# Shared maxima of two heads, x added by the store, and a layer norm on GpSimd

## The diff under test

The 256 columns of maxima of an even head go to the left half of the third bank and those of the following odd head to the right half. One reduction reads both after the odd head. The count of freed banks goes from six to five a pair of heads.

The load of x into SBUF and its addition on VectorE are gone. Instead a DMA copies x of one batch entry to the output in memory two bodies ahead, and the store, now issued by GpSimd, adds the gated product onto it.

The normalisation of the last layer norm moves from ScalarE (as scale and bias) to GpSimd (subtract mean, multiply by the reciprocal deviation), and the two GpSimd instructions that made the bias are gone. For the last batch entry, VectorE does this part.

```diff
@@ -839,6 +838,7 @@
     FILLS = 3
 
     MAX_PARTS = (((0, 3),), ((0, 2), (3 * P, 0)), ((0, 1),))
+    FREED = 5
 
     EXP_PARTS = (((0, 0),), ((0, 1), (3 * P, 3)), ((0, 2),))
...
@@ -868,14 +867,15 @@
     masked, pv_done, o_done = sem("masked"), sem("pv_done"), sem("o_done")
     ot_ready, rec_done, ot_done = sem("ot_ready"), sem("rec_done"), sem("ot_done")
     at_ready, at_done, op_ready, op_done = sem("at_ready"), sem("at_done"), sem("op_ready"), sem("op_done")
-    slot_copied, gathered, x_loaded = sem("slot_copied"), sem("gathered"), sem("xf_loaded")
+    slot_copied, gathered = sem("slot_copied"), sem("gathered")
+    x_copied = [sem(f"x_copied_{s}") for s in range(2)]
     out_stored = sem("out_stored")
 
-    fin_dve, fin_pool, fin_act = sem("fin_dve"), sem("fin_pool"), sem("fin_act")
-    D_MV, D_ALL = 2 * TT, 2 * TT + 4
-    F_EPS, F_RSTD, F_MEAN, F_SHIFT = range(1, 5)
-    F_AFFINE = ((5, 7), (6, 9), (8, 11), (10, 12))
-    F_ALL = F_SHIFT + 2 * TT
+    fin_dve, fin_pool = sem("fin_dve"), sem("fin_pool")
+    D_MV, D_ALL = 2 * TT, 2 * TT + 2
+    F_EPS, F_RSTD = range(1, 3)
+    F_NORM, F_GAMMA, F_BETA = (3, 4, 6, 9), (5, 7, 10, 12), (8, 11, 13, 14)
+    F_ALL = F_RSTD + 3 * TT
 
     def bodies(eng, body):
 
@@ -884,6 +884,11 @@
         for b in range(B + 2):
             body(b, **flags(b))
 
+    def freed(b, h, c):
+
+        pair, odd = divmod(NH * b + h, 2)
+        return FREED * pair + (FREED if c == 2 else 2 * odd + c + 1)
+
     def at(t, lag, b, cur, prev):
 
         u = t - lag
...
@@ -904,13 +909,18 @@
 
     def affine(eng, wait, m, t):
 
+        if t - LN_STEP in range(TT):
+            i = t - LN_STEP
+            wait(fin_pool, F_ALL * m + F_RSTD)
+            eng.tensor_scalar(x2[:, i, :], x2[:, i, :], fin_mv[:, i, 0:1], fin_r[:, i:i + 1],
+                              ALU.subtract, ALU.mult).then_inc(fin_pool, 1)
         if t - GAMMA_STEP in range(TT):
             i = t - GAMMA_STEP
-            wait(fin_act, TT * m + i + 1)
+            wait(fin_pool, F_ALL * m + F_NORM[i])
             eng.tensor_tensor(x2[:, i, :], x2[:, i, :], env["g1_row"], ALU.mult).then_inc(fin_pool, 1)
         if t - BETA_STEP in range(TT):
             i = t - BETA_STEP
-            wait(fin_pool, F_ALL * m + F_AFFINE[i][0])
+            wait(fin_pool, F_ALL * m + F_GAMMA[i])
             eng.tensor_tensor(x2[:, i, :], x2[:, i, :], env["be1_row"], ALU.add).then_inc(fin_pool, 1)
 
 
@@ -971,12 +981,9 @@
                         load_stack(sp, b + 1, (t - 3) // 2)
                     if t == 14 and nxt:
                         load_v(sp, b + 1)
-                    if t == 5 and prev2:
-                        at_least(sp, fin_dve, D_ALL * (b - 2))
-                        sp.dma_start(x_now[:], x_tiles[b - 2]).then_inc(x_loaded, 16)
-                    if t == 15 and prev2:
-                        sp.wait_ge(fin_dve, D_ALL * (b - 1))
-                        sp.dma_start(out_tiles[b - 2], out_sb[:]).then_inc(out_stored, 16)
+                    if t == 6 and cur:
+                        at_least(sp, x_copied[b % 2], 16 * (b // 2))
+                        sp.dma_start(env["out"][b], env["x"][b]).then_inc(x_copied[b % 2], 16)
 
             tokens_sync(sp)
             routing_sync(sp)
@@ -1016,7 +1023,10 @@
                     if h % 8 == 0 and c == 0:
                         for g in (2 * (h // 8), 2 * (h // 8) + 1):
                             pe.wait_ge(stack_in[b % 2][g], 5 * 16 * (b // 2 + 1))
-                    at_least(pe, max_free, FILLS * (NH * b + h) + c - 2)
+                    if (b, h) != (0, 0) and not (c == 2 and h % 2):
+                        pe.wait_ge(max_free, freed(b, h - 1, c))
+                    if c == 2 and h % 2:
+                        pe.wait_ge(max_ready, FILLS * (NH * b + h))
                 if then:
                     b_e, h_e = then
                     if h_e % 4 == 0 and c == 0:
@@ -1024,6 +1034,8 @@
                 for n in range(len(MAX_PARTS[c])):
                     if now:
                         col, i = MAX_PARTS[c][n]
+                        if c == 2:
+                            col = 2 * P * (h % 2)
                         scores_for_max(b, h, i, MAX_BANK + c, col)
                     if then:
                         if n == 0:
...
@@ -1146,12 +1158,6 @@
                 act.wait_ge(v_loaded, 16 * (b + 1))
                 at_least(act, pv_done, TT * (4 * b - 1) + j + 1)
                 a.activation(v_aug[:, j, :, 0:HD], v_next[:, j, :].rearrange("p (h d) -> p h d", d=HD), ACT.Copy).then_inc(vaug_done, 1)
-
-            def layernorm(m, i):
-
-                act.wait_ge(fin_pool, F_ALL * m + F_SHIFT)
-                a.activation(x2[:, i, :], x2[:, i, :], ACT.Identity, bias=fin_shift[:, i:i + 1],
-                             scale=fin_r[:, i:i + 1]).then_inc(fin_act, 1)
 
             def body(b, cur, prev, nxt, prev2):
                 for t in range(NH):
...
@@ -1181,6 +1185,12 @@
             v = nc.vector
 
             def maxima(b, h, c):
+                if c == 2:
+                    if h % 2:
+                        dve.wait_ge(max_ready, FILLS * (NH * b + h) + c + 1)
+                        v.tensor_reduce(mx[:, 1, h - 1:h + 1], psum[:, MAX_BANK + c, :].rearrange("p (a n) -> p a n", a=2),
+                                        axis=AX_X, op=ALU.max).then_inc(max_free, 1)
+                    return
                 dve.wait_ge(max_ready, FILLS * (NH * b + h) + c + 1)
                 for col, i in MAX_PARTS[c]:
                     last = v.tensor_reduce(mx[:, i, h:h + 1], psum[:, MAX_BANK + c, col:col + (i + 1) * P],
@@ -1189,7 +1199,7 @@
 
             def split_maxima(b, g):
 
-                dve.wait_ge(max_free, FILLS * (NH * b + 4 * g + 4))
+                dve.wait_ge(max_free, freed(b, 4 * g + 3, 2))
                 at_least(dve, mt_ready, 4 * b + g - 1)
                 m = mx[:, :, 4 * g:4 * g + 4]
                 parts = m_parts[:, g % 2]
@@ -1231,16 +1241,10 @@
 
                 pair = slice(2 * half, 2 * half + 2)
                 dve.wait_ge(gathered, 16 * TT * (m + 1))
-                dve.wait_ge(fin_pool, F_ALL * m + F_AFFINE[2 * half + 1][1])
-                v.scalar_tensor_tensor(out=gate[:, pair, :], in0=gate[:, pair, :], scalar=0.5, in1=x2[:, pair, :],
+                dve.wait_ge(fin_pool, F_ALL * m + F_BETA[2 * half + 1])
+                at_least(dve, out_stored, 16 * m)
+                v.scalar_tensor_tensor(out=out_sb[:, pair, :], in0=gate[:, pair, :], scalar=0.5, in1=x2[:, pair, :],
                                        op0=ALU.mult, op1=ALU.mult).then_inc(fin_dve, 1)
-
-            def add_x(m, half):
-                pair = slice(2 * half, 2 * half + 2)
-                dve.wait_ge(fin_dve, D_ALL * m + D_MV + half + 1)
-                dve.wait_ge(x_loaded, 16 * (m + 1))
-                at_least(dve, out_stored, 16 * m)
-                v.tensor_tensor(out_sb[:, pair, :], gate[:, pair, :], x_now[:, pair, :], ALU.add).then_inc(fin_dve, 1)
 
             def body(b, cur, prev, nxt, prev2):
                 for t in range(NH):
...
@@ -1303,12 +1305,14 @@
                 if t < TT:
                     pool.indirect_dma_start(gate[:, t, :], None, sorted_g,
                                             bass.IndirectOffsetOnAxis(ap=slot_now[:, t:t + 1], axis=0)).then_inc(gathered, 16)
+                if t == STORE_STEP:
+                    wait(fin_dve, D_ALL * (m + 1))
+                    wait(x_copied[m % 2], 16 * (m // 2 + 1))
+                    pool.dma_start(out_tiles[m], out_sb[:], accum_op=ALU.add).then_inc(out_stored, 16)
                 if t == FACTOR_STEP:
                     wait(fin_dve, D_ALL * m + D_MV)
                     after(F_EPS, g_.tensor_scalar(fin_r[:], fin_mv[:, :, 1], EPS, None, ALU.add))
-                    after(F_RSTD, g_.tensor_tensor(fin_r[:], fin_r[:], minus_half[:], ALU.pow))
-                    after(F_MEAN, g_.tensor_scalar(fin_shift[:], fin_mv[:, :, 0], -1.0, None, ALU.mult))
-                    g_.tensor_tensor(fin_shift[:], fin_shift[:], fin_r[:], ALU.mult).then_inc(fin_pool, 1)
+                    g_.tensor_tensor(fin_r[:], fin_r[:], minus_half[:], ALU.pow).then_inc(fin_pool, 1)
 
             def body(b, cur, prev, nxt, prev2):
                 for t in range(NH):
```

More of the change, by code:

```diff
@@ L82, in build @@
         v_all = nc.dram_tensor("v_all", [B, P, TT, D], F32).ap()
-        x_tiles = x.rearrange("b (t p) d -> b p t d", p=P)
         x_rows = x.rearrange("b (t p) d -> p (b t) d", p=P)
@@ L830, in attention @@
     MT = env["MT"]
-    split_qk, v_all, v_aug, unit, sorted_g, x_tiles, out_tiles = (
-        env[k] for k in ("split_qk", "v_all", "v_aug", "unit", "sorted_g", "x_tiles", "out_tiles"))
+    split_qk, v_all, v_aug, unit, sorted_g, out_tiles = (
+        env[k] for k in ("split_qk", "v_all", "v_aug", "unit", "sorted_g", "out_tiles"))
     ident_2, mask_2 = env["ident_2"], env["mask_2"]
@@ L852, in attention @@
     o_rec = sb("o_rec", [P, TT, 4])
```

(11 more changed lines are left out.)

## The computation

```python
xn = layernorm(x)                       # x: (8, 512, 256) float32
s  = attn(xn)                           # causal, 16 heads of 16
g  = silu(ffn(xn))                      # top-1 of 8 experts, then layer norm
out = x + s * g

def attn(xn):
    scores = q @ k.T / sqrt(16), masked causally
    proj = softmax(scores) @ v @ w_proj + b_proj
    y = proj + xn
    return (y - mean(y)) * rsqrt(var(y) + 1e-5) * ln_gamma + ln_beta
```

## The kernel as it stood

| What | Value |
|---|---|
| Time, median of 3 runs | 679.59 us (678.99 to 681.33) |
| The profiled execution's own time | 685.84 us |
| Span of the profiled execution | 684.1 us |
| TensorE matmul busy | 603.5 us, 88% |
| VectorE busy | 485.6 us, 71% |
| ScalarE busy | 384.9 us, 56% |
| GpSimd busy | 375.5 us, 55% |
| In the stretch 450 to 500 us: TensorE, VectorE, ScalarE, GpSimd | 45.8, 43.7, 40.4, 26.3 us |
| TensorE's mean granted clock | 0.917 of full speed |

### One profiled run, no edit

One profiled execution on the slowest core, in us unless ns is written; L12 is line 12 of the kernel. 1 busy time (PEld: TensorE's weight loads), 2 busy tenths in 40 slices (PEclk: granted clock), 3 DMA queues, 4 the chain that ended last, 5 costly groups with the idle time before them and its releaser, 6 DMA issues.

```text
span 684.1 us, 15371 instructions
## 1 busy us (share of the span) xinstructions
PE 603.5 (88%) x4862; PEld 369.1 (54%) x4863; DVE 485.6 (71%) x1223; ACT 384.9 (56%) x785; POOL 375.5 (55%) x698
## 2 busy tenths in 40 slices
PE   4799996899999999689899999898999999989962
PEld 2685442789888888453345445354454453544431
DVE  5746644256888888787777788679887886788425
ACT  2574342333333333167686786777967867779731
POOL 4440774188888888712234455635644556356562
PEclk9999999799999999858899899889998997999965
DMA  8897999224122221131122312313323123110212
GB/s 268 278 312 273 303 352 354 87 76 133 62 68 69 63 61 62 47 90 39 53 58 64 98 44 87 102 63 97 86 85 98 45 87 101 65 63 2 93 38 86
DMA packets 60834, 77.19 MB, mean 113 GB/s; under 512 B 9512, under 2 KB 48872, under 8 KB 60776
## 3 DMA queue, kind: packets, MB, share of 16 engines
q1 hardware_dynamic: 57512, 67.51, 31.4%
q0 software_dynamic: 3264, 8.94, 4.1%
HBM read 44.59 MB, written 31.36 MB: 111 GB/s over the span
## 4 chain that ended last, share of the span: by engine, by line
PE 38%; POOL 17%; ACT 13%; issue 10%; DVE 10%; DMA 6%; SPq 4%; POOLq 1%; DVEq 0%; ACTq 0%
PE psum L1050 10%; ACT region L1130 8%; PE psum L999 6%; PE psum L1087 5%; POOL sorted_x L421 4%; POOL factor L686 4%; PE psum L336 3%; POOL ends L696 3%; DVE mx L1186 3%; POOL factor L690 3%; PE psum L1009 3%; DMA XN<-in_x 2%; SPq L963 2%; PE psum L1069 2%; DMA work<-m_rows 2%
## 5 line engine op out<-in xcount | busy, mean ns | idle before, releaser
L1130 ACT ACTIVATE region<-psum,scales 128x512 f32<-128x512 f32 (+1 forms) x384 | 225.2, 616 | 86.0 <-PE psum L1009 77.4
L1186 DVE TENSOR_REDUCE mx<-psum 128x1 f32<-128x512 f32 (+3 forms) x512 | 224.4, 482 | 66.0 <-PE psum L1005 61.0
L1286 POOL TENSOR_SCALAR_AFFINE_SELECT region<-region 128x384 f32<-128x384 f32 x128 | 69.5, 543 | 184.5 <-ACT region L1130 184.5
L999 PE MATMUL psum<-work 48*128 48x512 f16 (+3 forms) x512 | 143.6, 324 | 12.6 <-DVE mx L1186 8.6
L1009 PE MATMUL psum<-work 50*128 50x512 f16 (+3 forms) x512 | 137.7, 322 | 17.9 <-ACT region L1130 16.8
L1050 PE MATMUL psum<-region,v_aug 128*32 128x512 f32 (+3 forms) x1024 | 108.6, 501 | 2.4 <-POOL region L1288 2.4
L1004 PE MATMUL psum<-mask,ident 64*128 64x128 bf16 x512 | 110.3, 233 | 0.0
L999 PEld LDWEIGHTS psum<-work 48*128 48x128 f16 x512 | 44.9, 97 | 107.8 <-DVE mx L1186 76.3
L1005 PE MATMUL psum<-mask,ident 64*128 64x64 bf16 x512 | 97.0, 198 | 0.0
L739 PE MATMUL psum<-region,ends 128*128 x312 | 73.9, 380 | 0.2 <-ACT ends L763 0.2
L768 ACT ACTIVATE ends<-ends 128x256 f32<-128x256 f32 x39 | 16.3, 417 | 99.1 <-POOL ends L698 99.1
(11 more groups left out here) (143 smaller groups left out, 1037.4 us busy)
## 6 DMA issues: line engine op xcount, KB each, us to landing
region<-in_w SPq DMA_DIRECT2D x16, 512.0 KB, 6.7
split_qk<-work SPq DMA_DIRECT2D x32, 256.0 KB, 7.5
work<-split_qk SPq DMA_DIRECT2D x128, 64.0 KB, 2.4
sorted_x<-ends SPq DMA_DIRECT2D x10, 514.0 KB, 5.6
sorted_g<-ends SPq DMA_DIRECT2D x39, 128.0 KB, 1.7
ends<-sorted_x SPq DMA_DIRECT2D x35, 128.5 KB, 2.1
v_all<-work SPq DMA_DIRECT2D x8, 512.0 KB, 5.0
work<-split_qk SPq DMA_DIRECT2D x32, 128.0 KB, 2.5
```

Source lines behind the costliest of these rows:

```text
L999: t_.matmul(psum[:, bank, col:col + n], q[:, i * P:n], k[:, 0:n], start=True, stop=False)
L1130: a.activation(probs[:, slot, c * T:c * T + n], psum[:, EXP_BANK + (FILLS * h + c) % 2, 0:n], ACT.Exp, scale=scales[:, 2:3]).then_inc(exp_ ...
L1186: last = v.tensor_reduce(mx[:, i, h:h + 1], psum[:, MAX_BANK + c, col:col + (i + 1) * P], axis=AX_X, op=ALU.max)
L1286: g_.affine_select(out=three, in_=three, compare_op=ALU.is_ge, fill=0.0, base=0, pattern=[[0, 3], [1, P]], channel_multiplier=-1)
```

## Forecast, written ahead of the run

No engine full; VectorE and ScalarE pace TensorE in the attention stage. A third of some 20 us relief gives 6 to 7 us, the drain about zero: 679.6 less 6 is 673.6 us, range 664 to 684.

## Measured

The edit cost 1.7% of the run time.

| What | Before | After |
|---|---|---|
| Time, median | 679.29 us (673.67 to 681.33, 4 runs) | 689.55 us (687.95 to 692.32, 4 runs) |
| The profiled execution's own time | 685.84 us | 687.95 us |
| Span of the profiled execution | 684.1 us | 686.2 us |
| VectorE busy | 485.6 us | 478.5 us |
| ScalarE busy | 384.9 us | 371.2 us |

The ratio is 1.0169, with an interval of 1.0096 to 1.0241: the change made the kernel slower by 1.7%.

A forecast was written before the change was run, and what follows sets the result against it.

The forecast's parts named there:

- a third of 20 us of relief would become time, 6 to 7 us: Attention stage: VectorE and ScalarE each lose some 20 us of work; a third counted as time, 6 to 7 us.
- the 58.9 us of idle weight loads behind VectorE: Attention stage, 350 to 640 us: of 84.9 us idle in the maxima's weight load, 58.9 stood behind VectorE's reductions.
- the shared reduction saves 0.155 us a pair: VectorE, attention stage: two reductions of 0.418 us become one of 0.681; 64 pairs give about 10 us.
- its rival: Odd heads grow 0.26 us on VectorE; half of 64 delays plus 2 us drain store: near 688 us (slower: 0.19).
- the drain nets to about zero: Drain: layer norm moved to VectorE and last addition gone, against a slower adding store; net about zero.
- 0.9 us was forecast: Drain: layer norm from 0.60 us on ScalarE to 0.42 on VectorE, one hop less, last addition of 0.69 us gone.
- The store was given 1 to 2 us more: Drain, after VectorE's end: the store must read and add in memory, allowed 1 to 2 us over the plain one.
- GpSimd has room, at 0.724 us for each normalisation: Attention stage: GpSimd, idle for long stretches behind the exponentials, takes the layer norm at perhaps 0.724 us each.

## Afterwards

### Why the prediction was wrong

The main cause of the slowdown is the drain, the stretch from the last masking of probabilities to the end of the kernel. In the profiled executions it took 38.6 us after the change against 30.1 us before, 8.5 us more, where the medians differ by 10.3 us. The last store takes 6.4 us more there (9.8 us against 3.4 us from VectorE's end to the end of the kernel), GpSimd's layer norm of the seventh batch entry 3.7 us more, and what lies between takes 1.6 us less. The rest, an estimated 2.4 us, was lost in the stage of the 128 heads, and with the shared reduction alone put in, the stage showed such a loss. The relief of VectorE and ScalarE gave nothing.

- **That a third of 20 us of relief would become time, 6 to 7 us.** This step failed. With the addition of x alone taken off VectorE, 16 heads at the full granted clock took 43.09 us, as before, though VectorE was busy 1.3 us less. With the layer norm alone taken off ScalarE they took 43.07 us, though ScalarE was busy 1.6 us less. I had read the 58.9 us of idle weight loads behind VectorE as a sign that VectorE paces TensorE. After the change that share fell to 41.9 us, and the idle time as a whole stayed (84.9 and 84.7 us). A large share of busy time on two engines says that they are nearly full, not that a step ends with them.
- **That the shared reduction saves 0.155 us a pair.** The durations were right (0.69 us for 512 columns, twice 0.42 before), and as time this failed. What counts is which instruction stands behind the reduction. With the shared bank alone, 16 heads took 43.57 us instead of 43.09. In the head where the longer reduction stands ahead of the residual for which the output projection waits, the projection waited 0.86 us instead of 0.60, and the step from that head to the next took 3.55 instead of 3.29 us. With the same reduction behind the residual that step took 2.65 us and 16 heads 42.43 us, and the kernel was 0.8% faster than before (ratio 0.9917, 0.9872 to 0.9962). The prediction named such a delay in its rival, as 0.26 us for each odd head. The 0.26 us were right for this one head of an entry; three other steps grew by 0.19, 0.18 and 0.10 us and one shrank by 0.23 us, and the runs do not trace the cause of these.
- **That the drain nets to about zero.** This step failed too, and by the larger amount. The part that was looked at, the eighth and last entry, was nearly right: from its last statistics to VectorE's end it went from 8.1 to 6.8 us, 1.3 us less where 0.9 us was forecast. Of this 1.2 us come with the addition of x gone and 0.1 us with the layer norm on VectorE, each measured alone. Two terms were missed. The store was given 1 to 2 us more, and took 6.4 us: 2.1 us for the adding and 4.3 us for the issue by GpSimd, whose closing record (DRAIN, behind its last instruction) now ends some 3 us behind the landing of the store. And the seventh entry, which GpSimd normalises in the same drain without heads to hide it, was left out: four instructions of 1.2 us hold the gating back, the gating takes 2.50 instead of 0.68 us beside GpSimd, and the last heads' normalising stands behind the gating. With that entry's work given to VectorE the drain fell from 38.6 to 34.8 us.
- **That GpSimd has room, at 0.724 us for each normalisation.** There was room in the stage: with the layer norm alone moved, 16 heads took no longer. But the instruction took 1.23 us, and where GpSimd was on the chain, that size counted.
- **Two small slips of the working.** VectorE ended at 680.6 us and not at 680.0, so the plain store took the last 3.4 us and not 4. And the rival on the other side does not add up to its 688 us: 8.3 us for half of 64 delays and 2 us for the store on top of 679.6 us make 689.9 us. That the measured 689.55 us lies so near is luck: the stage lost 2 to 3 us and not 8, and the drain 8.5 us and not 2.

The single parts do not add up by their medians (686.45, 682.63 and 683.19 us beside 683.22 us before), since these move with the granted clock. The stretches come nearer: 0.48 us for 16 heads for the shared bank and none for the two others, where the whole change has 0.34 us; and in the drain 4.2 us for the layer norm and 5.4 us for the store, together 9.6 us, where the whole change has 8.5 us. The clock granted in these drains lay between 0.60 and 0.70, which alone can move them: a drain with the instructions of the kernel before took 26.4 us at 0.78. At a like clock the whole change costs some 11 to 14 us (before 676.67 and 677.33 us at 0.934, after 687.95 to 691.04 us at 0.931 to 0.933), so up to some 3 us stay without a named place.

### What to carry to other kernels

Before work is taken off an engine, find an instruction whose wait ends with that work; then look at what stands right behind it in that engine's order, since a longer instruction ahead of an awaited short one loses more than a shorter sum gains. Moving the same reduction behind the instruction that another engine waits for turned a loss of 0.48 us for 16 heads into a gain of 0.66 us, nearly all of it in the one step where that wait was. Look at every item that falls into the drain, not the last one alone, and keep slow engines and slow kinds of store out of it. Look also at what an engine still does behind its last instruction: as long as GpSimd's ended early it cost nothing, and as the last issuer it held the end of the kernel some 3 us behind the landing.

### What the hardware showed that was not expected

- A multiply of two operands in SBUF on VectorE (128x512) took 2.50 us in the drain after the change, against 0.68 us alone. It was released at 656.28 us, and GpSimd was working through its last multiply and two additions until 658.2 us; its end came 0.6 us after theirs. With the seventh entry's layer norm on VectorE it took 0.68 us. By the Trainium skill, page "SBUF — State Buffer", section "SBUF: two separate sides", the two engines share a pair of ports as an exclusive lock, and a VectorE instruction with two SBUF inputs is blocked by a GpSimd instruction that reads SBUF; the trace agrees, and here the wait lasted over the rest of one GpSimd instruction and two more (the instruction took 2.49 and 2.50 us in two other traces).
- On GpSimd, subtracting and multiplying by two values per partition took 1.23 us for 128x256, a multiply of two tensors of that shape 0.72 to 0.81 us on the mean, and VectorE's own version about 0.41 us.
- A store of 512 KB landed 2.9 us after its issue by SyncE, 3.5 us by GpSimd, and 6.2 us by GpSimd with adding (medians of eight); the issue kept GpSimd busy for 0.89 and 1.43 us. The Trainium skill, page "DMA: Bandwidth & Descriptors", section "SWDGE vs HWDGE vs iDMA", has accumulating as a thing that only DMAs issued from GpSimd can do, so the two costs come together; that no other engine can issue it is not shown by a run here.
- GpSimd's closing record (DRAIN) took 5.9 us where GpSimd had issued no late store, 7.2 us behind a plain store and 9.3 us behind an adding one, and with a late store it ended 3 to 4 us after the landing. The span ended 0.2 us behind it. What it waits for is not shown.
